# Values from the context minus its last token, and the last key's product moved to the prologue, in a sparsemax cross-attention block

## The diff under test

The context is handed to the values' matmuls less its last token (GpSimd subtracts it, 128 x 512 elements a batch), so each weight multiplies v - v_last. As the weights of a row sum to 1, v_last times Wo (with both biases) is added to x once, in the prologue: it is made on TensorE, written to DRAM and read back spread over each batch's 32 rows. The last key's transpose, copy, load and two products go. The old values of the last key and the old row are still made for a general path that doesn't run here.

```diff
 queries, DVE, in the loop over the 16 tiles of x
+                    if g == BUFFERS + 1:
+                        dve.wait_ge(vl_t_made, 1)
+                        for m in range(NC):
+                            ins = v.tensor_scalar(vl_t[:, m, :], last_ps[:, D + m * B:D + (m + 1) * B], bv[:, m:m + 1], None, ALU.add)
+                        ins.then_inc(vl_t_kept, 1)
+                    if g == BUFFERS + 3:
+                        dve.wait_ge(base_made, 1)
+                        v.tensor_copy(base[:, :], row_ps[0:B, D:2 * D]).then_inc(base_kept, 1)
...
-                dve.wait_ge(row_added, 1)
                 dve.wait_ge(normed, NG)
-                v.tensor_tensor(x_sb[:, :, :], x_sb[:, :, :], row[:, :].unsqueeze(1).to_broadcast([P, NG, D]), ALU.add
-                                ).then_inc(row_added, 1)
+                dve.wait_ge(base_in, 16 * G)
+                v.tensor_tensor(x_sb[:, :, :], x_sb[:, :, :], base_wide[:, :, :], ALU.add).then_inc(row_added, 1)
 queries, SP, behind the first two context loads
+                sp.wait_ge(base_kept, 1)
+                sp.dma_start(base_dram, base[:, :]).then_inc(base_out, 16)
+                sp.wait_ge(base_out, 16)
+                per_batch = base_dram.rearrange("(g b) d -> b g d", b=G)
+                for b in range(G):
+                    sp.dma_start(base_wide[b * LQ:(b + 1) * LQ, :, :], per_batch[b].unsqueeze(0).to_broadcast([LQ, NG, D])
+                                 ).then_inc(base_in, 16)
 queries, PE
+                    if g == BUFFERS - 1:
+                        pe.wait_ge(w_in, len(weights) * 16)
+                        for m in range(NC):
+                            for c in range(NC):
+                                mm = nc.tensor.matmul(last_ps[:, D + m * B:D + (m + 1) * B], wv[:, c, m * P:(m + 1) * P], last[:, c, :],
+                                                      start=(c == 0), stop=(c == NC - 1))
+                        mm.then_inc(vl_t_made, 1)
+                    if g == BUFFERS + 1:
+                        pe.wait_ge(vl_t_kept, 1)
+                        pe.wait_ge(ones_made, 1)
+                        for c in range(NC):
+                            nc.tensor.matmul(row_ps[0:B, D:2 * D], vl_t[:, c, :], wo[:, c, :], start=(c == 0), stop=False)
+                        nc.tensor.matmul(row_ps[0:B, D:2 * D], ones[:, 0:B], bo[:, :], start=False, stop=True).then_inc(base_made, 1)
 fast_cross_attention, SP: the loads of vl (last values) go
-                        reload_vl(Tile(i, c - 3, 2))
 fast_cross_attention, GpSimd
+                def centre(g, b):
+                    n = g.n * G + b
+                    if b == 0:
+                        pool.wait_ge(ctx_in[g.c % 2], (g.half + 1) * 16)
+                    if not (g.c == 0 and b < 2):
+                        pool.wait_ge(v_made, n - 1)
+                    nc.gpsimd.tensor_tensor(ctx_c[:, b % 2], ctx_sb[:, g.c % 2, b, :, 0:LM],
+                                            ctx_sb[:, g.c % 2, b, :, LM:LK].to_broadcast([P, NC, LM]), ALU.subtract
+                                            ).then_inc(centred, 1)
...
                         if loads:
+                            centre(nxt, b)
                             block_diagonal(nxt.n * G + b, b % 2, nxt.c == 0 and b < 2)
 fast_cross_attention, PE: values, turn, output, project
+                    pe.wait_ge(centred, n + 1)
...
-                            mm = nc.tensor.matmul(v_ps[:, j * D:(j + 1) * D], ctx_sb[:, g.c % 2, b, c, j * P:(j + 1) * P],
+                            mm = nc.tensor.matmul(v_ps[:, j * D:(j + 1) * D], ctx_c[:, b % 2, c, j * P:(j + 1) * P],
...
-                            pe.wait_ge(sh_kept, NG * G * 2)
...
-                            pe.wait_ge(o_copied, n)
-                        if b == 1 and not g.c == 0:
-                            pe.wait_ge(y_copied, g.n)
...
-                    nc.tensor.transpose(last_token, s_sb[:, g.c % 4, b, :, LM], ident[:, :]).then_inc(a_turned, 1)
+                    mm.then_inc(a_turned, 1)
...
-                    if spare:
+                    if not (g.c == 0 and b == 0):
                         pe.wait_ge(o_copied, n)
...
-                        nc.tensor.matmul(o_ps[:, cols], vl[:, g.c % 2, b, cols], al_t[:, b % 2, :],
-                                         start=True, stop=False, skip_group_check=True)
...
-                                    a_t[:, b % 2, j, t * P:(t + 1) * P], start=False, stop=(j == 1), skip_group_check=True)
+                                    a_t[:, b % 2, j, t * P:(t + 1) * P], start=(j == 0), stop=(j == 1), skip_group_check=True)
...
-                def project(g, outputs):
+                def project(g):
                     pe.wait_ge(o_kept, g.n * G + G)
-                    pe.wait_ge(o_copied, g.n * G + G)
-                    if outputs:
-                        pe.wait_ge(a_kept, g.n * G + G + 1)
+                    if not g.c == 0:
+                        pe.wait_ge(y_copied, g.n)
 fast_cross_attention, ACT: keep_turned
-                    nc.scalar.activation(al_t[:, b % 2, :], last_token, ACT.Copy)
```

More of the change, by code:

```diff
@@ L57, in from_two, with queries @@
         return not (isinstance(self.n, int) and self.c < 2)
-def queries(nc, a, x_sb, ident, quad_mask, wk, wv, wo, bk, q_t, vl_dram, row, ctx_sb, ctx_in):
+def queries(nc, a, x_sb, ident, quad_mask, wk, wv, wo, bk, q_t, vl_dram, base_dram, row, ctx_sb, ctx_in):
     with ExitStack() as ctx:
@@ L75, in queries @@
         x_nt = sb("x_nt", [P, NC, B * LQ])
+        vl_t = sb("vl_t", [P, NC, B])
+        base = sb("base", [B, D])
+        base_wide = sb("base_wide", [P, NG, D])
         vl_wide = sb("vl_wide", [B, T, D])
@@ L82, in queries @@
         row_ps = ps("row_ps", [P, 512])
-        last_ps = ps("last_ps", [B, 512])
+        last_ps = ps("last_ps", [P, 512])
         x_in = [sem(f"x_in{i}") for i in range(4)]
@@ L90, in queries @@
         widened, vl_out = sem("widened"), sem("vl_out")
+        vl_t_made, vl_t_kept, base_made, base_kept = sem("vl_t_made"), sem("vl_t_kept"), sem("base_made"), sem("base_kept")
+        ones_made = sem("ones_made")
+        base_out, base_in = sem("base_out"), sem("base_in")
         weights = ((wv, "wv"), (wo, "wo"), (wk, "wk"), (bq, "bq"), (bk, "bk"), (bv, "bv"), (bo, "bo"),
@@ L112, in _ @@
             def _(pool):
+                nc.gpsimd.memset(ones[:, :], 1.0).then_inc(ones_made, 1)
+                pool.wait_ge(ones_made, 1)
                 nc.gpsimd.memset(vl_wide[:, :, :], 0.0).then_inc(prepared, 1)
-                nc.gpsimd.memset(ones[:, :], 1.0).then_inc(prepared, 1)
             @block.vector
@@ L154, in _ @@
                         ins.then_inc(prepared, 1)
-                dve.wait_ge(prepared, 4)
+                    if g == BUFFERS + 1:
[6 more added lines that the diff above has]
+                        v.tensor_copy(base[:, :], row_ps[0:B, D:2 * D]).then_inc(base_kept, 1)
+                dve.wait_ge(prepared, 3)
                 dve.wait_ge(last_made, 1)
                 for t in range(T):
-                    ins = v.tensor_copy(vl_wide[:, t, 64 * t:64 * t + 64], last_ps[:, 64 * t:64 * t + 64])
+                    ins = v.tensor_copy(vl_wide[:, t, 64 * t:64 * t + 64], last_ps[0:B, 64 * t:64 * t + 64])
                 ins.then_inc(widened, 1)
@@ L182, in _ @@
                     for n in projected_after(g):
-                        act.wait_ge(prepared, 4)
+                        act.wait_ge(prepared, 3)
                         for m in range(NC):
@@ L209, in _ @@
                             mm.then_inc(q_made, 1)
+                    if g == BUFFERS - 1:
[11 more added lines that the diff above has]
+                        nc.tensor.matmul(row_ps[0:B, D:2 * D], ones[:, 0:B], bo[:, :], start=False, stop=True).then_inc(base_made, 1)
                     if g == NG // 2:
-                        pe.wait_ge(w_in, len(weights) * 16)
                         for c in range(NC):
-                            mm = nc.tensor.matmul(last_ps[:, 0:D], last[:, c, :], wv[:, c, :], start=(c == 0), stop=(c == NC - 1))
+                            mm = nc.tensor.matmul(last_ps[0:B, 0:D], last[:, c, :], wv[:, c, :], start=(c == 0), stop=(c == NC - 1))
                         mm.then_inc(last_made, 1)
-                        pe.wait_ge(prepared, 4)
+                        pe.wait_ge(prepared, 3)
                         for c in range(NC):
@@ L259, in cross_attention, with fast_cross_attention @@
         vl_dram = nc.dram_tensor("last_values", [B, T, D], F32, kind="Internal").ap()
+        base_dram = nc.dram_tensor("projected_last_values", [B, D], F32, kind="Internal").ap()
         row = sb("row", [P, D])
         ctx_in = [sem("ctx_in0"), sem("ctx_in1")]
-        queries(nc, a, x_sb, ident, quad_mask, wk, wv, wo, bk, q_t, vl_dram, row, ctx_sb, ctx_in)
-        fast_cross_attention(nc, a, x_sb, ident, quad_mask, miss, wk, wv, wo, bk, q_t, vl_dram, ctx_sb, ctx_in, later, later_in)
```

(41 more changed lines are left out.)

## The computation

```python
x = x + xattn(layernorm(x), ctx, ctx, Wq, bq, Wk, bk, Wv, bv, Wo, bo)
x = x + attn(layernorm(x), ...)     # causal softmax, 16 heads
x = x + ffn(layernorm(x), ...)      # top-1 of 8 experts
# xattn
qh, kh, vh = heads(q @ Wq + bq), heads(k @ Wk + bk), heads(v @ Wv + bv)
attn = sparsemax(einsum('bhqd,bhkd->bhqk', qh, kh) * 0.25)   # rows sum to 1
out = einsum('bhqk,bhkd->bhqd', attn, vh) -> [B, 32, 256]
return out @ Wo + bo
```

## Where the time went without the edit

| | before |
|---|---|
| time, median of 3 runs | 1058.61 us (1057.78 to 1061.96) |
| span of the profiled execution | 1057.1 us |
| that execution's busy share: PE, DVE, ACT, POOL | 89%, 80%, 60%, 30% |
| PE, last-key products, whole span | x256, 64.9 us busy, mean 335 ns |
| DVE, sums above the threshold (L749, tau), whole span | x512, 231.3 us busy, mean 521 ns |
| prologue ends, first keys start | 41.7 us |

### Its profile

How to read it: one execution, slowest core, us unless ns; L and a number is a source line. 1 busy time by engine, 2 the same in 40 slices (tenths; PEclk the granted TensorE clock), 3 DMA queues, 4 the chain that set the end, 5 groups by cost and what they waited for, 6 DMA issues and landing times. The chain is left out here.

```text
span 1057.1 us, 20547 instructions
## 1 busy us (share of the span) xinstructions
PE 935.7 (89%) x5473; PEld 652.4 (62%) x5473; DVE 840.9 (80%) x3352; ACT 634.3 (60%) x1931; POOL 315.3 (30%) x554
## 2 busy tenths in 40 slices
PE   4996799899889989889989876858899999999998
PEld 2564466667657766657666654537676666667664
DVE  4269999999999999989999996014677776776765
ACT  2574699789869989869988966514322322232220
POOL 0010123333323333223323212324443434344331
PEclk9998989899989999989999956757898998999899
DMA  5011100110110111011010100020000000000000
GB/s 204 12 40 40 41 31 13 42 42 2 41 45 1 42 42 42 2 44 42 2 41 1 43 2 2 1 82 1 1 11 6 5 5 10 5 5 10 6 6 16
DMA packets 8454, 27.22 MB, mean 26 GB/s; under 512 B 2253, under 2 KB 4823, under 8 KB 6167
## 3 DMA queue, kind: packets, MB, share of 16 engines
q1 hardware_dynamic: 6900, 24.75, 6.6%
q10 hardware_dynamic: 1442, 1.19, 0.3%
HBM read 23.58 MB, written 2.36 MB: 25 GB/s over the span
## 5 line engine op out<-in xcount | busy, mean ns | idle before, releaser
L749 DVE SCALAR_TENSOR_TENSOR junk_v<-sh_sb,tau 128x257 bf16<-128x257 f32 x512 | 231.3, 521 | 1.1
L397 POOL TENSOR_TENSOR om<-o_sb,quad_mask 128x256 f32<-128x256 f32 x64 | 42.4, 663 | 365.7 <-ACT o_sb L594 365.7
L1300 PE MATMUL e_ps<-w_exp,xt 128*128 128x512 f32 x256 | 141.9, 684 | 0.0
L468 PE MATMUL k_ps<-ctx_sb,wk 128*128 128x257 f32 x512 | 132.4, 401 | 10.4 <-issue 9.3
L478 PE MATMUL v_ps<-wv,ctx_sb 128*128 128x256 f32 x512 | 127.9, 395 | 0.0
L632 ACT ACTIVATE s_sb<-s_sb,neg 128x257 f32<-128x257 f32 x256 | 126.4, 500 | 0.0
L490 PE MATMUL s_ps<-k_t,q_bd 64*128 64x258 f32 x512 | 93.0, 441 | 35.3 <-ACT sh_sb L611 34.9
L468 PEld LDWEIGHTS k_ps<-ctx_sb,wk 128*128 128x128 f32 x512 | 93.8, 194 | 44.6 <-issue 33.7
L716 DVE MAX8 top<-s_sb 128x8 f32<-128x257 f32 x256 | 98.9, 413 | 24.5 <-ACT s_sb L609 22.0
L749 DVE SCALAR_TENSOR_TENSOR junk_v<-sh_sb,low 128x257 bf16<-128x257 f32 x256 | 114.6, 516 | 0.6
L478 PEld LDWEIGHTS v_ps<-wv,ctx_sb 128*128 128x128 f32 x512 | 96.5, 199 | 16.9 <-issue 4.0
(11 more groups left out here) (184 smaller groups left out, 1747.5 us busy)
## 6 DMA issues: line engine op xcount, KB each, us to landing
ctx_sb<-in_ctx_t SPq DMA_DIRECT2D x16, 1028.0 KB, 4.8
x_sb<-in_x SPq DMA_DIRECT2D x4, 512.0 KB, 6.4
w_exp<-in_w_exp SPq DMA_DIRECT2D x1, 2048.0 KB, 8.0
out_x<-acc SPq DMA_DIRECT2D x16, 128.0 KB, 1.7
ctx_sb<-in_w_qkv SPq DMA_DIRECT2D x1, 768.0 KB
wq<-in_wq ACTq DMA_DIRECT2D x1, 256.0 KB, 7.8
wv<-in_wv ACTq DMA_DIRECT2D x1, 256.0 KB
wo<-in_wo ACTq DMA_DIRECT2D x1, 256.0 KB
```

What stands on the lines that cost most here:

```text
L468: mm = nc.tensor.matmul(k_ps[:, m, 0:LK], wk[:, c, m * P:(m + 1) * P], ctx_sb[:, g.c % 2, b, c, :], start=(c == 0), stop=(c == NC - 1))
L749: newton.post(v.scalar_tensor_tensor(junk_v[:, r % JUNK, :], row, t[:, 0, r:r + 1], row, ALU.is_gt, ALU.mult, accum_out=total[:, 0, r:r + 1]))
L1300: mm = nc.tensor.matmul(e_ps[:, p % 2, :], xt2[:, g.c % 2, c, :], w_exp[:, c, p * 512:(p + 1) * 512], start=(c == 0), stop=(c == NC - 1))
```

## A guess before measuring

The prediction took VectorE to set the pace in the loop of cross attention. Its terms summed as 1058.6 - 6 (loop idle time) - 7 (drain) + 16 (VectorE slowed by GpSimd) + 5 (prologue), about 1067 us, range 1044 to 1086 us.

## Timing with the edit

The edit cost 4.3% of the run time.

The changed kernel takes 1103.74 us (1101.8 to 1105.46, 4 runs) against 1058.25 us before on the same chip: a ratio of 1.0427, 95% interval 1.0404 to 1.0450. It is 45.5 us slower. The profiled execution has a span of 1103.0 us.

The account below looks back on a forecast made before the run.

Parts of the forecast that it names:

- VectorE held up by GpSimd: Cross attention loop: GpSimd's added subtraction slows VectorE; 43 us computed from MAX8 times, 16 us charged.
- Idle time in the search: Cross attention loop: the removed last-key work can only close VectorE's idle time, under 4%; -6 us.
- The drain: Behind the search, where about eight batches drain: the removed last-key work lies on the chain; -7 us.
- The prologue: Before the first keys: the addition waits for a DRAM round trip and 2 MB broadcast, with 14 more small matmuls; +5 us.
- Values waiting for GpSimd, rarely: Cross attention loop: GpSimd waits 5.6 us before each gather, so values matmuls should rarely wait for it; no time charged.
- The way to the other side: Whole kernel: GpSimd doesn't slow VectorE, loop idle time goes, drain shortens by 10 us; about 1048 us (faster by over 0.5%: 0.24).

## Afterwards

### Why the prediction was wrong

The cause of the slowdown is GpSimd's subtraction of the last token, and it acts on VectorE, not on TensorE that reads its result. VectorE sets the pace of the search. Its operations with two tensors stand still while the subtraction (1.14 us, 64 times) runs: an operation of 16 elements in each partition took 1.00 us under one, where its mean was 0.19. Its tensor-scalar operations, with one tensor, do so too; MAX8 and the reciprocals don't. With the values made from the context as loaded, and nobody waiting for the subtraction, the changed kernel took 1102.9 us; with the subtraction left out as well, 1058.3 us. That is 44.6 us, and VectorE's busy time moved by 46.2 us. Added to the kernel before, with its result read by nobody, the same subtraction cost 35.2 us.

**VectorE held up by GpSimd, +16 us forecast.** This is the step that failed. The direction was right, the term was mis-sized: 44.6 us measured. GpSimd's own time was even shorter than estimated (1.14 us a batch against 1.34); what was charged for VectorE was too low. The prediction computed 43 us first, from MAX8 taking 353 ns with GpSimd at rest and 415 ns beside it, then charged 16 because other operations than MAX8 may suffer less. It is the reverse: MAX8 doesn't suffer at all (413 ns before, 414 after), and the sums with two tensors do (mean 521 to 556 ns; a single one took up to 1.33 us, where it takes 0.48 alone). The 43 us came near only by chance, since their evidence was a misread row. "1.41 us x4" is a merged stretch whose instructions overlap in the records, each starting before the last one's end; divided by four it gives 353 ns, and that was set against a mean of single durations, 415 ns (four of those would be 1.66 us). A single MAX8 of the kernel before, with GpSimd at rest (start us, us):

```profile
59.70 0.43 DVE L716 MAX8 top<-s_sb 128x8 f32<-128x257 f32 x1 [3.71 <-ACT s_sb L609]
```

So the two numbers never differed because of GpSimd. The evidence that was there to be read was in the single instructions of the kernel before: sums with two tensors of 0.48 us alone, and of up to 0.98 us beside GpSimd's products.

**Idle time in the search, -6 us forecast.** Without the subtraction and with the old prologue the search took 550.0 us instead of 553.5, and with the new prologue 552.6: 0.9 to 3.5 us. The reasoning held, the term was too large: with VectorE as the limit, 55 us less of TensorE's work in the search (439.9 us busy instead of 494.7) brings almost nothing.

**The drain, -7 us forecast.** This is the stretch behind the search, in which the last tiles are finished. From the last thresholds to self attention it shortened by 12 us where the subtraction was left out (59.1 to 46.8 or 47.2 us) and by 5.8 us in the changed kernel. 3.5 of the 12 us are a shorter wait between cross attention and self attention (5.85 to 2.35 us), which has no instructions and whose length nothing here explains; 8.4 to 8.8 us are the drain itself, where 7 were forecast. The changed kernel is 6.5 us behind those. With the subtraction kept and only the wait for it left out the stretch took 48.0 us, so the subtraction is not what lengthens it. 2.9 of the 6.5 us are again that wait (5.25 us there). For the rest the granted clock fits, 0.60 from 699 to 752 us against 0.72 in the kernel without the subtraction, but this was not tested.

**The prologue, +5 us forecast.** The first keys start 5.4 us later, of it a wait of 7.71 us for the broadcast that the query projections partly cover. But it costs more than that: putting the old prologue back in the kernel without the subtraction saved 12.6 us by the medians, of which 8.3 lie up to the first thresholds and the rest is unexplained. TensorE comes out of the longer idle stretch (4.42 us) with its clock down (0.57 from 47.0 to 50.5 us), and its first eight matmuls take 3.41 us instead of 1.98. The stretch up to the first thresholds is 5.3 us longer in the changed kernel, but only 1.7 us where the subtraction is left out, so most of that is the subtraction's.

**Values waiting for GpSimd, rarely.** TensorE did wait, 14 times and 32.0 us in all, but this is not the loss: without the wait the time was 1102.9 against 1103.7 us. It came onto the path where the subtraction was written with tensor-scalar instructions, 1.95 us a batch; that kernel took 1097.1 us, with VectorE blocked for half as long and idle for 18 us more.

**The way to the other side**, GpSimd doing no harm and 1048 us: with the subtraction left out and the old prologue the kernel took 1045.7 us, but with the prologue that the change needs 1058.3. So even with a free subtraction the change as it stands would have gained nothing. With 44.6 us in place of 16 and 12.6 in place of 5, the forecast's sum would be 1103 us.

### What to carry to other kernels

GpSimd that waits for most of its time is not free room while VectorE sets the pace: count, for VectorE, how much of its time goes to instructions that read two tensors (and to tensor-scalar ones), and price GpSimd's added tensor-tensor work against it (0.7 us of VectorE for each 1.17 us operation here). Work taken off an engine that isn't the limit is worth what it gives in the stages where that engine is (8 to 9 us in the drain, 1 to 3.5 us in the search of 550). Before a duration is compared with another, see whether the row is one instruction or a merged stretch.

### What the runs showed of the hardware

VectorE's hold-up depends on the form of GpSimd's instruction. Under the tensor-tensor subtraction single two-tensor operations take up to 1.33 us; beside the tensor-scalar form of the same subtraction they take 0.69 us near its start and 0.48 us, their time alone, for the rest of its 1 us. The Trainium skill, page SBUF — State Buffer, section SBUF: two separate sides, has whichever of the two starts first hold the pair of ports that VectorE and GpSimd share for the whole instruction. The tensor-tensor form behaves so here (1.00 us for an operation of 0.19); the tensor-scalar form doesn't hold VectorE for its whole length, and there the measurement decides. Why it doesn't, no run here shows.

VectorE's one-tensor operations differ among themselves: under the tensor-tensor subtraction a tensor-scalar operation of 16 elements took 1.00 us instead of 0.16, while MAX8 (0.41 us) and reciprocals (0.25 us) kept their times.

GpSimd pays too: its subtraction takes 1.04 us in the fill, where VectorE rests, and up to 1.26 us in the search.
